# Mixture-of-experts return of a six-stage decoder: the last expert scatters into its own table, the other experts' rows are added on VectorE ahead of it

## The chip, the cores and the metric

The kernel runs on one core of a Trainium2 chip. A core has TensorE (PE: matmuls; its weight loads are shown as PEld), VectorE (DVE), ScalarE (ACT), GpSimd (POOL) and SyncE (SP, which here only starts DMAs), with SBUF as working memory and eight PSUM banks (`bank`) for matmul results. Each engine runs its own list of instructions in order and waits on semaphores. DMAs started by SP go through one queue, the indirect ones by POOL through another, and all run on the same 16 DMA engines.

The metric is the device time of one execution in microseconds (us). The kernel before takes 1265.55 us, the median of three runs (1264.61 to 1268.59).

## The reference, cut to what matters

Six stages follow each other, each `x = layernorm(x + stage(x))`: linear attention, cross attention, a gated feed-forward, a rotary-like attention, a second cross attention, and a mixture of experts. `x` is 32 blocks of 128 tokens by 128 features, float32. The change concerns the last stage:

```python
# 8 experts, top 2, xf: 4096 tokens x 128, P = 8192 pairs (token, choice), capacity 1281
k_probs, k_idx = jax.lax.top_k(probs, K)              # two different experts per token
k_probs = k_probs / jnp.sum(k_probs, axis=-1, keepdims=True)
...
buf = jnp.zeros((E, capacity, H), x.dtype).at[flat_e, slot].add(dispatched)
h = jax.nn.silu(jnp.einsum('ech,ehf->ecf', buf, w1))
out_buf = jnp.einsum('ecf,efh->ech', h, w2)
pair_out = out_buf[flat_e, slot] * keep[:, None].astype(x.dtype)
combined = jnp.sum(pair_out.reshape(N, K, H) * k_probs[..., None], axis=1)
return combined.reshape(B, T, H) + x                  # and the caller: layernorm(x + this)
```

So the last layer norm is taken of `2 x + pair 0 + pair 1`. The two choices of a token are two different experts, so each expert holds at most one pair of a token.

## The kernel before, in words

Everything is written by hand, with explicit semaphores; no scheduler and no pool moves an instruction. Each stage is a set of five programs (one per engine) that yield at fixed points, and `merged` (a fixed list) says in which order the stages' pieces are put behind each other on every engine. For the last stage, `mixture`, all that matters here is its last piece, which stands after everything else on each engine.

**Tables in HBM.** `slots` has a row for each of 8 x 1320 expert slots: 128 features, the number of the pair that sits in it, and its weight. `pairs` has a row for each of the 2 x 4096 pairs: the gated outputs. Both are filled with defaults at the start of the program, in `linear_attention` (L1076 to 1084): SP sends four DMAs of each from two SBUF tiles, `L0a_void` and `L0a_zero`, 9.5 MB in all. They are needed only in the fifth stage, where `dispatch` (L269 to 282) waits for the semaphore `filled`.

**The experts.** For each expert `e` SP loads its 1320 rows into `xg[.., e % 3, ..]`. The rows go in three chunks (4, 4 and 3 groups of 120 rows), 24 steps `k` in all. A step is: PE transposes (`gathered`), ACT and DVE split the result into a high and a low part (`higher`, `lower`), PE multiplies with w1 (`hidden`), ACT takes the silu, PE multiplies with w2 (`output`), and DVE multiplies with the gate weights into `yo` (`gated`, L1801 to 1809). POOL then scatters each group of 120 rows by an indirect DMA into `pairs`, at the pair numbers that stand in `xg` (L1664 to 1671); each adds 16 to `back[e % 3]`.

**The end ("the tail").** SP waits until the scatters of the last three experts have landed (L1639), then loads for each of eight groups `c` of four token blocks the two rows of every token, `ab[:, c % 4, 0]` and `ab[:, c % 4, 1]`, 256 KB each (`gather`, L1642 to 1645). Four groups are loaded at once, and the others follow one by one, each after the output of group `c - 4` has been sent, since `ab` has four buffers. PE sums in PSUM with three float32 matmuls of 128x512 per group (L1745 to 1747): `idn2` (twice the identity) times `xs`, and the identity times each of the two pair tiles. DVE takes the layer norm's statistics (L1824 to 1830), POOL computes scale and shift (L1675 to 1683), ACT applies them (L1785), and SP sends the group out (L1651). PSUM banks 2 to 5 are used in turn, so that PE's group `c` also waits for ACT's group `c - 4`.

## Time and profile before

| | |
|---|---|
| median of three runs | 1265.55 us |
| the profiled execution | 1263.84 us, its span 1262.1 us |
| mean granted TensorE clock | 0.938 of full speed |
| busy: PE, DVE, ACT, POOL | 1071.3, 705.9, 627.5, 585.0 us |
| DMA moved | 47.43 MB, mean 38 GB/s |

The span is the stretch from the first to the last instruction of the profiled execution; 1.74 us of its time lie outside. A row of a list says when something started (us from the span's start), how long it took, on which engine and line of the kernel, what it wrote and read, how often, and in brackets how long the engine had been idle and what ended that. "issue" there means that nothing which the profile shows was waited for. `SPq` and the like are the parts of an engine that start DMAs or handle semaphores. A float32 matmul stands as two records (x2).

### The profile page before, as it was taken

What the parts mean: (1) busy time and instruction counts of PE and PEld (TensorE: products, weight loads), DVE (VectorE), ACT (ScalarE), POOL (GpSimd) and SP (SyncE); (2) the same over time, 40 slices, a digit from 0 to 9 for tenths busy, and PEclk for the clock granted to TensorE, in tenths of its full rate; (3) what the DMA queues carried; (4) which work ended last, traced back from release to release, by engine and by line L of the source; (5) the groups of instructions that cost most, each with busy time, mean ns of one, the idle gap of its engine ahead of it and who ended that gap; (6) DMA issues with size and microseconds to landing.
All of it is one profiled execution on the core that took longest, in us unless ns stands there. A gap on an engine that the chain in (4) does not pass through costs nothing.

```text
span 1262.1 us, 31873 instructions
## 1 busy us (share of the span) xinstructions
PE 1071.3 (85%) x12052; PEld 831.7 (66%) x12052; DVE 705.9 (56%) x1992; ACT 627.5 (50%) x1467; POOL 585.0 (46%) x1107
## 2 busy tenths in 40 slices
PE   5899989999889999999788988788878722999955
PEld 4788856666668888888656655566555522999942
DVE  2576756887754464455556665578888850211203
ACT  3566636777633333333266676566655511444413
POOL 1444434775520000011357775446777773466643
PEclk9899959999989999999889999999999965999978
DMA  8500003000000000000000000040111104122224
GB/s 259 169 3 2 3 9 109 15 15 15 3 16 1 1 1 1 1 1 1 13 11 2 2 2 2 8 153 24 36 42 38 32 26 78 36 55 36 57 91 134
DMA packets 44826, 47.43 MB, mean 38 GB/s; under 512 B 7466, under 2 KB 37957, under 8 KB 43300
## 3 DMA queue, kind: packets, MB, share of 16 engines
q1 hardware_dynamic: 39092, 38.32, 11.0%
q0 software_dynamic: 4864, 6.08, 1.7%
q8 instruction: 99, 1.62, 0.5%
q10 hardware_dynamic: 720, 0.98, 0.2%
q14 instruction: 51, 0.42, 0.1%
HBM read 25.42 MB, written 21.45 MB: 37 GB/s over the span
## 4 chain that ended last, share of the span: by engine, by line
PE 59%; DVE 17%; issue 10%; ACT 6%; POOL 5%; DMA 2%; ACTq 0%; POOLq 0%; SPq 0%; DVEq 0%
PE bank L35 18%; PE bank L1722 6%; PE bank L352 4%; DVE L1x_nmax L655 4%; DVE L0x_nmax L655 3%; PE bank L1141 3%; PE bank L842 2%; PE bank L1162 2%; PE bank L878 2%; PE bank L373 2%; PE bank L838 2%; POOL slots L280 2%; PE bank L1423 2%; PE bank L1171 1%; ACT L1a_probs L917 1%
## 5 line engine op out<-in xcount | busy, mean ns | idle before, releaser
L1669 POOL DMA_INDIRECT pairs<-L1f_yo,L1f_xg x88 | 87.9, 998 | 75.5 <-DVE L1f_yo L1806 50.4
L35 PE MATMUL bank<-L0f_a_high,L0f_h_high 128*128 128x512 f32 x256 | 102.1, 399 | 3.8 <-DVE L0f_a_low L28 3.8
L1370 POOL TENSOR_TENSOR L0f_vare<-L0f_mv,C_eps 128x4 f32<-128x4 f32 x8 | 2.2, 277 | 217.1 <-DVE L0f_mv L1530 217.1
L655 DVE TENSOR_REDUCE L0x_nmax<-bank 128x4 bf16<-128x512 f32 x128 | 81.3, 677 | 38.3 <-PE bank L373 38.3
L35 PE MATMUL bank<-L0f_a_high,L0f_h_low 128*128 128x512 f32 x256 | 100.6, 393 | 0.0
L35 PE MATMUL bank<-L0f_a_low,L0f_h_high 128*128 128x512 f32 x256 | 100.5, 392 | 0.0
L655 DVE TENSOR_REDUCE L1x_nmax<-bank 128x4 bf16<-128x512 f32 x128 | 81.2, 678 | 26.1 <-PE bank L373 26.1
L516 ACT ACTIVATE L1x_probs<-bank 128x512 f32<-128x512 f32 x128 | 73.0, 603 | 21.7 <-PE bank L357 21.7
L516 ACT ACTIVATE L0x_probs<-bank 128x512 f32<-128x512 f32 x128 | 73.0, 602 | 19.0 <-PE bank L357 18.9
L1722 PEld LDWEIGHTS bank<-L1f_w,L1f_hid 128*120 128x120 f32 x704 | 80.0, 183 | 1.0
L1722 PE MATMUL bank<-L1f_w,L1f_hid 128*120 128x128 f32 x704 | 80.6, 273 | 0.0
L1806 DVE TENSOR_TENSOR L1f_yo<-bank,L1f_xg 120x512 f32<-120x512 f32 (+1 forms) x24 | 15.5, 647 | 105.2 <-PE bank L1722 105.2
L280 POOL DMA_INDIRECT slots<-C_xs,L1r_idx x64 | 64.1, 1002 | 19.4 <-issue 17.1
L917 ACT ACTIVATE L1a_probs<-bank 128x512 f32<-128x512 f32 x128 | 66.3, 610 | 2.4 <-PE bank L842 2.3
L1561 DVE SCALAR_TENSOR_TENSOR L0f_a<-bank,L0f_sh,L0f_gate 128x512 f32<-128x512 f32 x32 | 23.9, 747 | 76.8 <-PE bank L35 40.7
L1237 ACT ACTIVATE L0a_ex<-bank,L0a_lnm 128x256 f32<-128x256 f32 x128 | 50.2, 475 | 22.6 <-PE bank L1141 22.6
L1763 ACT CAST L1f_x_high<-bank 128x480 fp32r<-128x480 f32 (+1 forms) x24 | 12.7, 527 | 94.7 <-PE bank L1698 94.7
L35 PEld LDWEIGHTS bank<-L0f_a_high,L0f_h_high 128*128 128x128 f32 x256 | 48.5, 189 | 16.8 <-DVE L0f_a_low L28 7.2
L780 POOL TENSOR_TENSOR L1a_xs<-C_xs,L1a_sc 128x256 f32<-128x256 f32 x64 | 50.9, 816 | 16.7 <-PE bank L852 16.5
L352 PE MATMUL bank<-L1x_qm,L1x_kT 32*128 32x512 f32 x256 | 37.9, 659 | 23.8 <-DVE L1x_nmax L655 23.8
L1771 ACT ACTIVATE L1f_hid<-bank 128x480 f32<-128x480 f32 (+1 forms) x96 | 51.3, 539 | 12.3 <-PE bank L35 8.8
L1491 ACT ACTIVATE L0f_a<-bank,L0f_sh 128x512 f32<-128x512 f32 x32 | 22.1, 690 | 69.3 <-PE bank L35 69.3
(305 smaller groups left out, 3118.6 us busy)
## 6 DMA issues: line engine op xcount, KB each, us to landing
slots<-L0a_void SPq DMA_DIRECT2D x4, 1340.6 KB, 17.8
L1f_xg<-slots SPq DMA_DIRECT2D x8, 670.3 KB, 6.0
pairs<-L0a_zero SPq DMA_DIRECT2D x4, 1024.0 KB, 18.8
L1f_w<-in_e SPq DMA_DIRECT2D x2, 2048.0 KB, 10.7
L1f_ab<-pairs SPq DMA_DIRECT2D x16, 256.0 KB, 3.7
L0x_c<-in_ctx SPq DMA_DIRECT2D x32, 64.0 KB, 1.9
L1x_c<-in_ctx SPq DMA_DIRECT2D x32, 64.0 KB, 2.2
C_xs<-C_xs SPq DMA_DIRECT2D x32, 64.0 KB, 1.8
```

The lines of the kernel that those rows point to most:

```text
L35: mm = pe.matmul(out, w.bitcast(F32R), x.bitcast(F32R), start=start and k == 0, stop=stop and k == 2)
L280: pool.indirect_dma_start(rt.parts[2], bass.IndirectOffsetOnAxis(ap=rt.idx[:, k, n:n + 1], axis=0), core.xs[:, n, k, :], None, bounds_chec ...
L352: pe.matmul(bank_of("keys", t, g), kT[rows, t % 4, :], qm[rows, t % 4, :, :], start=True, stop=False, skip_group_check=True)
L516: act.activation(probs[:, t % 2, 4 * g:4 * g + 4, :], bank_of("keys", t, g), ACT.Exp, scale=float(DK) ** -0.5).then_inc(s_ex, 1)
L655: dve.tensor_reduce(nmax[:, m % 2, 32 * g:32 * g + 4], bank_of("rows", m, g).rearrange("p (h k) -> p h k", k=P), AX_X, ALU.max, negate=Tru ...
L780: pool.tensor_tensor(xs[:, a % 2, k], heads, sc[:, k], ALU.mult).then_inc(s_xs, 1)
L917: act.activation(probs[:, t % 2, 4 * r:4 * r + 4, :], p_st[r][:, :], ACT.Exp, scale=float(2 * DK) ** -0.5).then_inc(s_ex, 1)
L1141: mm = pe.matmul(out, lhs, rhs, start=(part % 2 == 0), stop=(part % 2 == 1), skip_group_check=True)
L1237: ins = act.activation(ex[:, z % 2, r, :], p_z[r][:, 0:2 * P], ACT.Exp, bias=lnm[:, :])
L1669: pool.indirect_dma_start(parts[3], bass.IndirectOffsetOnAxis(ap=at, axis=0), yo[0:TS, e % 2, t, :], None, bounds_check=TOP_K * NB * P - 1 ...
L1722: mm = pe.matmul(p[6 + k % 2][0:TS, t * P:(t + 1) * P], hid[:, k % 2, f, t * TS:(t + 1) * TS], w2_s[:, e, f, :], start=(f == 0), stop=(f = ...
L1771: act.activation(hid[:, k % 2, f, 0:n], p[2 + f][:, 0:n], ACT.Silu).then_inc(s_si, 1)
```

## The change

- The program has one more table, `finals`, with one row per token (4096), filled with zeros at the start by two more DMAs of 1 MB each from `L0a_zero`. `dispatch`, and SP ahead of the third stage's loads, wait for 160 on `filled` where `dispatch` waited for 128.
- The last expert's POOL scatters go to `finals`. The row is the pair number modulo 4096, computed by two small DVE instructions (`last_rows`) ahead of step 21's `gated`.
- SP waits for the scatters of experts 5 and 6 only, then loads both pair tiles of each group from `pairs`; groups 4 to 7 follow as DVE has read the buffer of group `c - 4`.
- DVE adds them in place, `xs = 2 xs + ab0`, then `xs = xs + ab1` (`summed_ahead`), groups 0 to 3 between `gated` of step 22 and of step 23 (the last), groups 4 to 7 behind step 23.
- After that, and after the last expert's scatters, SP loads one tile per group, from `finals`. PE sums with two matmuls per group: the identity times `xs`, which waits only for DVE's sum, and the identity times the `finals` tile. `idn2` is gone.

```diff
             g = rt.group_of(n)
             first, count = rt.GROUPS[g]
             if n == first:
-                pool.wait_ge(core.filled, 128)
+                pool.wait_ge(core.filled, 160)
                 pool.wait_ge(rt.ready, rt.n_ready)
                 pool.wait_ge(rt.s_ix, 2 * g + 2)
                 pool.wait_ge(rt.twice[g % 3], 16 * count * (g // 3 + 1))
...
         yield
         for t in STEPS:
             if t == 6:
-                table, returns, filled = fills
+                table, returns, last_returns, filled = fills
                 sp.wait_ge(blank, 6)
                 for n in range(4):
                     sp.dma_start(table[:, 22 * n:22 * n + 22, :], void[0:120, :, :]).then_inc(filled, 16)
                     sp.dma_start(returns[:, 16 * P * n:16 * P * n + 16 * P], zero[:, :]).then_inc(filled, 16)
+                for n in range(2):
+                    sp.dma_start(last_returns[:, 16 * P * n:16 * P * n + 16 * P], zero[:, :]).then_inc(filled, 16)
             yield
 
     def gpsimd(pool):
...
 
     def sync(sp):
         before.tiles_free(sp)
+        sp.wait_ge(core.filled, 160)
         for dst, src in ((raw[0], w1), (raw[1], w2), (w3_s[:, :, :], w3),
                          (so[:, :], s_out.partition_broadcast(P)), (sh[:, :, :], s_hidden)):
             sp.dma_start(dst, src).then_inc(consts[0], 16)
...
                 sp.wait_ge(back[e % 3], 16 * NT * (e // 3))
             sp.dma_start(xg[0:TS, e % 3, :, :],
                          parts[0][e].rearrange("(t p) d -> p t d", p=TS)).then_inc(gl[e % 3], 16)
-        for e in range(E - 3, E):
+        for e in (E - 3, E - 2):
             sp.wait_ge(back[e % 3], 16 * NT * (e // 3 + 1))
-
-        def gather(c):
+        for c in range(NC):
+            if c >= 4:
+                sp.wait_ge(s_su, 2 * (c - 3))
             for k in range(TOP_K):
                 sp.dma_start(ab[:, c % 4, k, :, :],
                              parts[1][k, :, 4 * c:4 * c + 4, :]).then_inc(al[c % 4], 16)
 
+        def gather(c):
+            sp.dma_start(ab[:, c % 4, 0, :, :], parts[4][:, 4 * c:4 * c + 4, :]).then_inc(al[c % 4], 16)
+
+        sp.wait_ge(s_su, 2 * NC)
+        sp.wait_ge(back[(E - 1) % 3], 16 * NT * ((E - 1) // 3 + 1))
         for c in range(4):
             gather(c)
         for c in range(NC):
...
         for e in range(E):
             for q, (t0, n) in enumerate(CHUNK):
                 pool.wait_ge(s_ev, NQ * e + q + 1)
+                last = e == E - 1
+                if last:
+                    pool.wait_ge(s_row, 2)
                 for t in range(t0, t0 + n):
-                    at = xg[0:TS, e % 3, t, P:P + 1].bitcast(I32)
-                    pool.indirect_dma_start(parts[3], bass.IndirectOffsetOnAxis(ap=at, axis=0),
-                                            yo[0:TS, e % 2, t, :], None, bounds_check=TOP_K * NB * P - 1,
+                    at = row[0:TS, t:t + 1] if last else xg[0:TS, e % 3, t, P:P + 1].bitcast(I32)
+                    pool.indirect_dma_start(parts[5 if last else 3], bass.IndirectOffsetOnAxis(ap=at, axis=0),
+                                            yo[0:TS, e % 2, t, :], None,
+                                            bounds_check=(1 if last else TOP_K) * NB * P - 1,
                                             oob_is_err=False).then_inc(back[e % 3], 16)
         for c in range(NC):
             b = c % 2
...
             output(k)
 
         for c in range(NC):
-            pe.wait_ge(al[c % 4], 32 * (c // 4 + 1))
+            pe.wait_ge(s_su, 2 * (c + 1))
             if c >= 4:
                 pe.wait_ge(s_ln, lo + CT * (c - 3))
             else:
                 pe.wait_ge(s_si, F * STEPS)
-            if c == 0:
-                pe.wait_ge(s_pr, 1)
             out = p[2 + c % 4][:, :]
-            pe.matmul(out, idn2[:, :], xs[:, 4 * c:4 * c + 4, 0, 0:P], start=True, stop=False)
-            pe.matmul(out, idn[:, :], ab[:, c % 4, 0, :, :], start=False, stop=False)
-            pe.matmul(out, idn[:, :], ab[:, c % 4, 1, :, :], start=False, stop=True).then_inc(s_z, 1)
+            pe.matmul(out, idn[:, :], xs[:, 4 * c:4 * c + 4, 0, 0:P], start=True, stop=False)
+            pe.wait_ge(al[c % 4], 32 * NC // 4 + 16 * (c // 4 + 1))
+            pe.matmul(out, idn[:, :], ab[:, c % 4, 0, :, :], start=False, stop=True).then_inc(s_z, 1)
 
         yield
 
...
                               xg[0:TS, e % 3, t0:t0 + n, P + 1:ROW].broadcast_to([TS, n, P]),
                               ALU.mult).then_inc(s_ev, 1)
 
+        def last_rows():
+            pair = xg[0:TS, (E - 1) % 3, :, P:P + 1].bitcast(I32).rearrange("p t o -> p (t o)")
+            dve.wait_ge(gl[(E - 1) % 3], 16 * ((E - 1) // 3 + 1))
+            dve.tensor_scalar(past[0:TS, :], pair, float(NB * P), -float(NB * P), ALU.is_ge, ALU.mult).then_inc(s_row, 1)
+            dve.wait_ge(s_row, 1)
+            dve.tensor_tensor(row[0:TS, :], past[0:TS, :], pair, ALU.add).then_inc(s_row, 1)
+
+        def summed_ahead(c):
+            x = xs[:, 4 * c:4 * c + 4, 0, 0:P]
+            dve.wait_ge(al[c % 4], 32 * (c // 4 + 1))
+            dve.scalar_tensor_tensor(x, x, 2.0, ab[:, c % 4, 0, :, :], ALU.mult, ALU.add).then_inc(s_su, 1)
+            dve.wait_ge(s_su, 2 * c + 1)
+            dve.tensor_tensor(x, x, ab[:, c % 4, 1, :, :], ALU.add).then_inc(s_su, 1)
+
         lower(0)
         lower(1)
         for k in range(STEPS):
             if k + 2 < STEPS:
                 lower(k + 2)
+            if k == STEPS - NQ:
+                last_rows()
             gated(k)
+            if k >= STEPS - 2:
+                for c in range(4):
+                    summed_ahead(4 * (k - STEPS + 2) + c)
 
         for c in range(NC):
             b = c % 2
...
     chunks = out.rearrange("(c t) p d -> c t p d", t=CT)
     slots = nc.dram_tensor("slots", (8 * 1320, P + 2), F32, kind="Internal").ap()
     pairs = nc.dram_tensor("pairs", (2 * NB * P, P), F32, kind="Internal").ap()
+    finals = nc.dram_tensor("finals", (NB * P, P), F32, kind="Internal").ap()
     parts = (slots.rearrange("(e s) d -> e s d", e=8), pairs.rearrange("(k p t) d -> k p t d", k=2, p=P),
-             slots, pairs)
+             slots, pairs, finals.rearrange("(p t) d -> p t d", p=P), finals)
     core.filled = core.tiles.sem("tables_filled")
 
     l0a = linear_attention(core, "L0a", "left", d["x"], d["w_qkvo0"], d["b_qkv0"], d["b_o0"], d["feat_norm"],
                            d["own_head"], d["ident"],
                            (slots.rearrange("(p n) d -> p n d", p=120), pairs.rearrange("(p n) d -> p (n d)", p=P),
-                            core.filled))
+                            finals.rearrange("(p n) d -> p (n d)", p=P), core.filled))
     l0x = softmax_attention(core, "L0x", "right", [bank[k] for k in (0, 2, 3, 4, 5, 6, 7, 1)], AfterLinear(l0a),
                             d["ctx"], d["w_qkvo1"], d["b_qkv1"], d["b_o1"], d["group_rows"])
     l0a.tiles.free()
```

What stands on DVE behind the last weight-side `lower`, first before, then in the change (L1806 is `gated` before, L1816 in the change; L1831 and L1833 are the two instructions of `summed_ahead`):

```order
L28 TENSOR_TENSOR L1f_x_low<-bank,L1f_x_high 128x360
L1806 TENSOR_TENSOR L1f_yo<-bank,L1f_xg 120x512 x2
L1806 TENSOR_TENSOR L1f_yo<-bank,L1f_xg 120x384
```

```order
L28 TENSOR_TENSOR L1f_x_low<-bank,L1f_x_high 128x360
L1824 TENSOR_SCALAR L1f_past<-L1f_xg 120x11
L1826 ISA L1f_row<-L1f_xg,L1f_past 120x22
L1816 TENSOR_TENSOR L1f_yo<-bank,L1f_xg 120x512 x2
L1831 SCALAR_TENSOR_TENSOR C_xs<-C_xs,L1f_ab 128x4x128
L1833 TENSOR_TENSOR C_xs<-C_xs,L1f_ab 128x4x128
...
L1816 TENSOR_TENSOR L1f_yo<-bank,L1f_xg 120x384
L1831 SCALAR_TENSOR_TENSOR C_xs<-C_xs,L1f_ab 128x4x128
L1833 TENSOR_TENSOR C_xs<-C_xs,L1f_ab 128x4x128
```

Two small instructions stand ahead of step 21's `gated`, eight additions (four such pairs) stand between the `gated` of steps 22 and 23, and eight more behind it.

What SP starts in the tail, before and in the change (`L1f_xg` are the experts' rows, `L1f_ab` the pair tiles, `L1f_y` the result):

```order
L1637 DMA L1f_xg<-slots 120x11x130 x8
L1644 DMA L1f_ab<-pairs 128x512 x8
L1651 DMA out<-L1f_y 128x4x128
L1644 DMA L1f_ab<-pairs 128x512 x2
L1651 DMA out<-L1f_y 128x4x128
```

```order
L1640 DMA L1f_xg<-slots 120x11x130 x8
L1648 DMA L1f_ab<-pairs 128x512 x16
L1652 DMA L1f_ab<-finals 128x512 x4
L1660 DMA out<-L1f_y 128x4x128
L1652 DMA L1f_ab<-finals 128x512
L1660 DMA out<-L1f_y 128x4x128
```

All sixteen loads from `pairs` now stand ahead of the first load that depends on the last expert, and the last expert's loads are eight where there were sixteen.

## Rows read from the trace of the kernel before

**Rows 1.** The page's first line: span and instructions.
```profile
span 1262.1 us, 31873 instructions
```

**Rows 2.** Chain that ended last, in the tail: start us, us, what.
```profile
1219.15 2.27 DMA pairs<-L1f_yo,L1f_xg
1221.51 0.34 SPq L1644
...
1225.14 2.08 PE bank L1745 x2
1227.21 1.61 PE bank L1746 x2
1228.82 0.87 PE bank L1747 x2
...
1234.88 0.51 SPq L1644
1235.43 3.84 DMA L1f_ab<-pairs
```

**Rows 3.** DVE in order of time: statistics of groups 0, 1, 4 and 7.
```profile
1229.72 0.89 DVE L1824 BATCH_NORM_STATS2 L1f_stats<-bank 128x6 f32<-128x128 f32 x4 [16.72 <-PE bank L1747]
1232.29 0.89 DVE L1824 BATCH_NORM_STATS2 L1f_stats<-bank 128x6 f32<-128x128 f32 x4 [1.20 <-PE bank L1747]
...
1242.19 0.89 DVE L1824 BATCH_NORM_STATS2 L1f_stats<-bank 128x6 f32<-128x128 f32 x4 [3.37 <-PE bank L1747]
...
1249.96 0.89 DVE L1824 BATCH_NORM_STATS2 L1f_stats<-bank 128x6 f32<-128x128 f32 x4 [1.20 <-PE bank L1747]
```

**Rows 4.** DVE in order of time: the `gated` of steps 22 and 23.
```profile
1209.82 0.69 DVE L1806 TENSOR_TENSOR L1f_yo<-bank,L1f_xg 120x512 f32<-120x512 f32 x1 [4.80 <-PE bank L1722]
1212.44 0.56 DVE L1806 TENSOR_TENSOR L1f_yo<-bank,L1f_xg 120x384 f32<-120x384 f32 x1 [1.93 <-PE bank L1722]
```

**Rows 5.** POOL in order of time: experts 6 and 7 scattering.
```profile
1201.87 1.00 POOL L1669 DMA_INDIRECT pairs<-L1f_yo,L1f_xg  x1 [0.30 <-issue]
...
1211.34 1.00 POOL L1669 DMA_INDIRECT pairs<-L1f_yo,L1f_xg  x1 [0.59 <-issue]
...
1216.55 1.00 POOL L1669 DMA_INDIRECT pairs<-L1f_yo,L1f_xg  x1 [0.30 <-issue]
...
1219.15 1.00 POOL L1669 DMA_INDIRECT pairs<-L1f_yo,L1f_xg  x1 [0.30 <-issue]
```

**Rows 6.** DVE by form: a float32 instruction on two SBUF tiles of 128x512.
```profile
L28 DVE TENSOR_TENSOR L0f_a_low<-L0f_a,L0f_a_high 128x512 fp32r<-128x512 f32 x64 | 45.6, 712 | 2.2
```

**Rows 7.** The tile `L1f_ab`: its loads, from issue to landing.
```profile
DMA to landing us min/median/max: 2.7/3.7/6.1
```

**Rows 8.** Stretches of the tail: busy time of each engine, then clock, DMA share, GB/s.
```profile
1225.00:1229.00 4.00, 3.86 (x5) 1.70 (x6) 0.00 (x0) 0.00 (x0) 0.00 (x0) 0.55 0.97 331
1229.00:1237.50 8.50, 8.40 (x20) 3.42 (x18) 4.08 (x28) 3.01 (x8) 4.25 (x11) 1.00 0.27 79
1237.50:1239.30 1.80, 0.00 (x0) 0.00 (x0) 1.28 (x9) 1.29 (x4) 0.73 (x5) 1.00 0.96 294
```

**Rows 9.** POOL in order of time, fifth stage: one indirect DMA of `dispatch`.
```profile
1032.90 0.97 POOL L280 DMA_INDIRECT slots<-C_xs,L1r_idx  x1 [0.30 <-issue]
```

**Rows 10.** DVE in order of time, same moment: instructions that read two SBUF tiles.
```profile
1033.16 0.19 DVE L598 SCALAR_TENSOR_TENSOR L1r_far<-L1r_eq,L1r_io 128x32 f32<-128x32 f32 x1
...
1033.60 0.19 DVE L600 TENSOR_TENSOR L1r_o<-L1r_far,L1r_i 128x32 f32<-128x32 f32 x1
```

**Rows 11.** Stretches at the start, while and after the tables are filled.
```profile
20.00:40.00 20.00, 17.26 (x278) 14.45 (x279) 11.05 (x26) 11.80 (x39) 4.84 (x10) 1.00 0.97 292
50.00:55.00 5.00, 1.69 (x9) 1.69 (x9) 1.12 (x4) 0.63 (x3) 0.63 (x2) 0.60 0.13 47
```

**Rows 12.** PE in order of time, first stage: the instruction behind the gap.
```profile
53.31 0.37 PE L1181 MATMUL bank<-L0a_xb,C_idn 128*128 128x128 f32 x1 [3.70 <-issue]
```

**Rows 13.** The page's DMA queues: packets, MB, share of the 16 engines.
```profile
q8 instruction: 99, 1.62, 0.5%
```

5 lines of the change are left out of this document (2 added, 3 removed).

## The prediction

> **What bounds the kernel now.** I read the page first: a span of 1262.1 us in a profiled execution of 1263.84 [rows 1]. Then, since the change works at the end, the chain of waits from 1190 us on, and then DVE and POOL in order of time there. In the chain [rows 2] you should see that the last indirect scatter starts at 1219.15 and is followed by 2.27 us of landing; the loads of the pair rows wait for exactly this, and PE starts only at 1225.14. The tail has three limits in turn. Groups 0 to 3 are bounded by PE: statistics of group 1 come 2.57 us behind group 0 [rows 3], which is three matmuls at some 0.86 us each; the first ones are slow (2.08 and 1.61 against 0.87 [rows 2]), with a granted clock of 0.55 between 1225 and 1229, mostly the lower level, 1.2 GHz, after TensorE had idled, and of 1.00 behind it [rows 8]. Group 4 is bounded by a loop through SP: group 0's statistics at 1229.72, scale, output, then the load of group 4 at 1234.88, whose second half lands 3.84 us behind 1235.43 [rows 2]; statistics of group 4 at 1242.19. Then PE again, to the statistics of group 7 at 1249.96 [rows 3]. What follows them (aggregation, POOL, ACT, output, barrier) takes 1262.1 - 1249.96 = 12.1 us, and the change leaves it alone. So the question is when group 7's statistics start.
>
> **When the tail may start.** In the change, two things come ahead of the first `finals` load: the last scatter, and DVE's sixteen additions. Expert 6's last scatter starts at 1201.87 [rows 5], so it has landed by about 1204.1 (the 2.27 again), and the sixteen loads from `pairs` begin there: beside the matmuls of expert 7, where the DMA engines have little to do. At 331 GB/s while loads run [rows 8], 256 KB is 0.8 us, so groups 0 to 3 (2 MB) are there by 1204.1 + 2.7 [rows 7] + 6.4 = 1213.2, the first at about 1208.
>
> An addition reads two SBUF tiles of 128x512 float32. The nearest row is the subtraction of that shape, 0.712 us [rows 6]; chained instructions on DVE follow each other with some 0.03 us (0.22 us from one 0.19 us instruction to the next: 1033.16 to 1033.60 is two of them [rows 10]). Eight cost 8 x 0.74 = 5.9 us. Step 22's `gated` ends at 1209.82 + 0.69 = 1210.51 [rows 4]. Groups 0 to 3 are summed until 1216.4, with each load there ahead of its turn. Only then comes step 23's `gated`, which before stood at 1212.44: PE is done by then and does not wait for it, but POOL does. It ends at 1216.4 + 0.56 = 1217.0. POOL before started its next scatter 0.83 us behind `gated`'s end (1210.51 to 1211.34 [rows 4, 5]), so the last three start at 1217.8 where they started at 1216.55: 1.3 us late. This is the price of the order on DVE; its cover was the four scatters of step 22 (1211.34 to 1216.55), and the eight additions outlast it. The last scatter lands at 1219.15 + 1.3 + 2.27 = 1222.7. DVE's second eight run until 1217.0 + 5.9 = 1222.9; their loads are started as the buffers come free, from about 1212, and the last pair (1216.4 + 0.5 + 2.7 + 0.8 = 1220.4) is there in time. So SP starts at about 1223.0 instead of 1221.5: **1.5 us lost**. The bounds: 0 if the additions took at most 0.5 us each, and 4.8 us if each of the last seven scatters were held by a 0.7 us addition (below).
>
> **The Trainium skill against this.** The indirect DMAs beside DVE instructions with two SBUF inputs took 0.97 us, and the DVE instructions 0.19 us [rows 9, 10]: neither is longer than elsewhere. "SBUF — State Buffer", section "SBUF: two separate sides", of the Trainium skill says that VectorE with two SBUF inputs and a GpSimd operation that reads SBUF shut each other out for a whole instruction. By that rule POOL's scatters and the additions would take turns; by the rows they do not, though there the DVE instructions were four times shorter. I go by the rows and keep the rule as a rival.
>
> **The tail itself.** One load of 256 KB per group instead of two. The first pair took 1225.14 - 1221.51 = 3.6 us from SP's start, with 0.4 us for the second start, so one tile needs about 3.0: PE starts on it at 1226.0. The product of `xs` for group 0 is already done then (it needs only DVE's sum), so one slow matmul (2.0) leads to statistics at 1228.1, before 1229.72: 1.6 gained. Group 1 has two matmuls, at the low clock in most of their time (1.6 + 1.3): 1231.0. Groups 2 and 3 have two at full clock, 1.72 each: 1232.7 and 1234.5. From a group's statistics to the start of the next load that it frees took 5.16 us (1229.72 to 1234.88 [rows 2, 3]); they are spread over DVE, POOL, ACT and SP one after the other, so that each of these has less than 1.9 us of work per group and hides beside PE, just. From there the tile needs 3.0 to 3.8 (before: 3.84 for the second of two, with an output ahead of it), I take 3.5, and one matmul 0.9. So group c + 4 follows group c by 9.6 us, which the chain before had at 12.5 (1229.72 to 1242.19). Group 4: 1237.7. Group 5: 1240.6. Group 6: 1242.3. Group 7: 1234.5 + 9.6 = 1244.1, with up to 0.8 more if the clock falls where PE now waits between groups; it did not in the 1.8 us gap before [rows 8]. I take half of that: 1244.5, before 1249.96. **Gain 5.4 us**, all costs of the paragraph before included. From 7.5 (3.0 us for a tile, full clock at once, nothing lost ahead) down to 3.5 (3.8 us, low clock at the end, SP 1 us later).
>
> **The start of the program.** 2.1 MB more are written to HBM, behind the other 9.5. At 292 GB/s [rows 11] that is 7.2 us more of full DMA engines; before, they were nearly idle from 50 to 55 us (share 0.13). The first stage has its data by then, and SP's new wait stands in front of the third stage's loads, over 100 us later, so both cost nothing. But something else travels there: the instruction blocks, 99 of them, 16 KB each [rows 13]. In [rows 12] PE sits idle for 3.70 us, with no semaphore to blame, just as the fill ends, and the clock afterwards is at 0.60 for that stretch [rows 11]. I read this as PE having run out of instructions because a block was held up by the fill. "Runtime: NRT & Kernel Launch", section "Instruction fetch mechanics", of the Trainium skill has it that fetching is mostly hidden; this row speaks against it, since nothing else released PE. A longer fill could hold up this block longer, or the next. The blocks are 16 KB for some 250 instructions (99 for PE's 24,104 records), and at 278 matmuls and 279 weight loads in 20 us [rows 11] one lasts about 9 us, more at the low clock; the next request after the gap thus falls near the end of the longer fill and has time. I take 0, with bounds from +7.2 us (the block comes only once the queue is empty) to -3.7 (the block happens to come early, and the gap goes).
>
> **Nothing** I count for: the two small instructions of `last_rows` (DVE sat idle for 4.80 us ahead of a step's `gated` [rows 4]), POOL's scatter to another table (same form), the missing `idn2` instruction.
>
> **Sum.** 1263.84 - 5.4 = 1258.4 for an execution like the profiled one, which was 1.7 below the median of the runs; against the median 1265.55 - 5.4 = **1260.2 us**.
>
> **Rivals.**
> 1. *The fill holds PE's instructions up longer.* For it: the gap of 3.70 us at the end of the fill; against it: PE ran through the thirty us of full DMA ahead of it with no such gap, so blocks do get through. The price is up to 7.2 us, and some 1 to 2 us more at the low clock behind it. It decides from 5.4 us on; in full, 1265.55 - 5.4 + 7.2 + 2 = 1269.4, slower. Halfway, no change.
> 2. *Additions and scatters take turns.* Seven scatters are each held for up to one addition of 0.7 us, and SP starts 4.8 us late instead of 1.5: 1260.2 + 3.3 = 1263.5; if DVE loses up to 1.0 us in three additions as well, 1266. For it speaks nothing in the rows, against it [rows 9, 10]. This is the rule of the Trainium skill's page on SBUF.
> 3. *PE's clock stays low through the tail*, since it now has a third less to do: then a group costs 3.4 us in place of 1.72. Group 3 would come 3.7 us later, and its own matmul 0.8: 1260.2 + 4.5 = 1264.7, no change. Against it: PE is at work without a pause from 1226 to 1234.5, about what brought the clock back before.
> 4. *The gap at the fill shrinks*, and the low clock behind it with it: 1260.2 - 5 = 1255.
>
> **Chances.** Forecast 0.60 (its own range 1258 to 1262.5), rival 1 0.14 (half of it slower), rival 2 0.10, rival 3 0.08, rival 4 0.08. About 0.3% (3.8 us) is what a measurement of this kernel can tell from no change. Faster by more: 0.52 of the forecast's 0.60, all of rival 4 and a little of the others, 0.62. Slower: half of rival 1, and what is left of rival 2, 0.10. Same: 0.28. The range that holds 8 of 10 reaches from rival 4's side to the middle of rival 1: 1256 to 1266.5.
>
> **What would show it.** In the trace of the changed kernel: additions of 0.7 us without idle time; step 23's `gated` ending 6.5 us behind step 22's; the last scatter 1.3 us late and SP's first `finals` load some 1.5 us later than before; the statistics of groups 0 and 7 at 1.6 and 5.4 us less. Wrong would be: scatters of more than 1.0 us or more than 0.3 us apart (rival 2), a granted clock well under 1.00 from 1230 on (rival 3), and everything shifted already at 70 us (rivals 1 and 4).

## The result, and the profile after

| | before | changed |
|---|---|---|
| median, 4 executions of each side by side | 1267.03 us (1264.61 to 1268.59) | 1252.52 us (1251.36 to 1256.98) |
| ratio, with its 95% interval | | 0.9894 [0.9862, 0.9925] |
| the profiled execution, mean granted clock | 1263.84 us, 0.938 | 1251.36 us, 0.951 |
| median of all executions of the case | 1263.26 us (88) | 1257.46 us (16) |

The first comparison has the change 14.5 us faster, where 5.4 were forecast, and its median lies below the range's end of 1256. The last row is what the later runs made of it: 5.8 us. How both can be so is what the experiments are about. Ratios and intervals, here and below, leave out executions that lie over 1.5% above the fastest of their kernel (11 of the 88 of before, 2 of the 16 of the changed kernel), while medians leave out none, so a gap between medians can be larger than the ratio beside it.

The page's first line, of the changed kernel:

```profile
span 1249.2 us, 31842 instructions
```

The span is 12.9 us shorter [rows 1]. To see where, take one instruction ahead of the tail that both kernels have, `gated` of step 22: it starts at 1209.82 before [rows 4] and at 1201.06 in the changed kernel. So 8.8 us were there before the tail began, and 4.1 us are the tail's. DVE in order of time in the changed kernel (start us, us, engine, line, what, idle time in brackets; L1816 is `gated` of steps 22 and 23, L1831 and L1833 the additions, L1853 the statistics of groups 0, 1, 3, 4 and 7):

```profile
1201.06 0.69 DVE L1816 TENSOR_TENSOR L1f_yo<-bank,L1f_xg 120x512 f32<-120x512 f32 x1 [4.80 <-PE bank L1735]
1201.67 0.68 DVE L1831 SCALAR_TENSOR_TENSOR C_xs<-C_xs,L1f_ab 128x512 f32<-128x512 f32 x1
...
1206.37 0.69 DVE L1833 TENSOR_TENSOR C_xs<-C_xs,L1f_ab 128x512 f32<-128x512 f32 x1
1206.98 0.55 DVE L1816 TENSOR_TENSOR L1f_yo<-bank,L1f_xg 120x384 f32<-120x384 f32 x1
...
1209.05 0.69 DVE L1831 SCALAR_TENSOR_TENSOR C_xs<-C_xs,L1f_ab 128x512 f32<-128x512 f32 x1 [0.19 <-DMA L1f_ab<-pairs]
...
1211.72 0.69 DVE L1831 SCALAR_TENSOR_TENSOR C_xs<-C_xs,L1f_ab 128x512 f32<-128x512 f32 x1 [1.26 <-DMA L1f_ab<-pairs]
...
1213.91 0.69 DVE L1833 TENSOR_TENSOR C_xs<-C_xs,L1f_ab 128x512 f32<-128x512 f32 x1
1219.55 0.89 DVE L1853 BATCH_NORM_STATS2 L1f_stats<-bank 128x6 f32<-128x128 f32 x4 [4.95 <-PE bank L1758]
1222.97 0.89 DVE L1853 BATCH_NORM_STATS2 L1f_stats<-bank 128x6 f32<-128x128 f32 x4 [2.04 <-PE bank L1758]
...
1226.62 0.89 DVE L1853 BATCH_NORM_STATS2 L1f_stats<-bank 128x6 f32<-128x128 f32 x4 [0.34 <-PE bank L1758]
1229.10 0.89 DVE L1853 BATCH_NORM_STATS2 L1f_stats<-bank 128x6 f32<-128x128 f32 x4 [1.10 <-PE bank L1758]
...
1237.11 0.89 DVE L1853 BATCH_NORM_STATS2 L1f_stats<-bank 128x6 f32<-128x128 f32 x4 [0.34 <-PE bank L1758]
```

Read here: step 23's `gated` comes without idle time, 5.9 us behind step 22's; the additions follow each other but for two waits, 1.45 us in all; group 7's statistics start 36.05 us behind step 22's `gated`, where before it was 1249.96 - 1209.82 = 40.14 [rows 3, 4].

The last scatters on POOL, beside those additions (before they took 1.00 each [rows 5]):

```profile
1202.58 1.37 POOL L1681 DMA_INDIRECT finals<-L1f_yo,L1f_row  x1 [0.59 <-issue]
1204.25 1.02 POOL L1681 DMA_INDIRECT finals<-L1f_yo,L1f_row  x1 [0.30 <-issue]
...
1208.36 1.37 POOL L1681 DMA_INDIRECT finals<-L1f_yo,L1f_row  x1 [0.42 <-issue]
1210.04 1.30 POOL L1681 DMA_INDIRECT finals<-L1f_yo,L1f_row  x1 [0.30 <-issue]
1211.64 1.00 POOL L1681 DMA_INDIRECT finals<-L1f_yo,L1f_row  x1 [0.30 <-issue]
```

The chain that ended last, from the last addition on (start us, us, what):

```profile
1213.91 0.70 DVE C_xs L1833
1214.61 0.02 issue
1214.63 2.77 DMA L1f_ab<-finals
1217.40 0.04 issue
1217.44 2.08 PE bank L1758 x2
1219.52 1.71 PE bank L1756 x2
...
1229.57 0.39 SPq L1660
1229.96 0.04 issue
1230.00 4.19 DMA L1f_ab<-finals
```

SP's first load now waits for DVE, not for a scatter as in [rows 2]. The tail by stretches (stretch, its length, busy time and count of PE, of PE's weight loads, DVE, ACT and POOL, then granted clock, DMA share, GB/s):

```profile
1217.00:1221.00 4.00, 3.56 (x4) 1.51 (x5) 1.34 (x9) 0.00 (x0) 0.00 (x0) 0.50 0.50 174
1221.00:1227.00 6.00, 6.00 (x13) 2.53 (x11) 3.06 (x20) 2.40 (x7) 3.71 (x11) 0.81 0.29 78
1227.00:1238.00 11.00, 7.25 (x16) 2.41 (x14) 5.87 (x39) 6.63 (x18) 6.53 (x17) 1.00 0.58 173
```

The clock is at the lower level, 1.2 GHz, while PE starts on the tail. Here it stays there until 1223.2, 5.8 us behind PE's start on the `finals` tiles and into group 2's work; before, it rose at 1228.6, 3.5 us behind PE's start and still in group 0's (0.55 up to 1229 and 1.00 behind it [rows 8]).

Now the 8.8 us ahead of the tail. Counted from ScalarE's first instruction, the two profiled executions are within 0.2 us of each other at 93 us, and 8.7 apart at 189; from there to 1190 us they stay 8.7 to 8.8 apart. The same stretch in both, first before, then the changed kernel:

```profile
160.00:190.00 30.00, 23.98 (x199) 16.20 (x197) 14.56 (x31) 8.71 (x28) 9.55 (x22) 0.56 0.03 9
```

```profile
160.00:190.00 30.00, 22.41 (x316) 16.01 (x319) 19.43 (x43) 13.92 (x43) 11.41 (x25) 0.94 0.13 40
```

It is the hand-over from the first attention (L0a) to the cross-attention (L0x). The program there is the same in both kernels, word for word; PE's records in the stretch are 199 matmuls at a granted clock of 0.56 in one and 316 at 0.94 in the other. In the trace of before the clock is at 1.2 GHz from 163.6 us on for 30.7 us; in the changed kernel from 168.5 for 3.4 us.

Two theories. **A**: the change itself keeps the clock up there, by what it shifts at the start. **B**: executions of either kernel differ there by chance, and the change is worth its tail alone.

### The profile page after: what moved, and what is told of

The parts are those of the page before. It is cut to its first block, busy times and chain, and to the rows that moved or that the text cites. A ratio compares the mean times of both kernels' runs of the same rounds, so it can differ in the third digit from the quotient of the medians.

```text
span 1249.2 us, 31842 instructions
## 1 busy us (share of the span) xinstructions
PE 1050.0 (84%) x12005; PEld 822.3 (66%) x12036; DVE 717.2 (57%) x2009; ACT 626.6 (50%) x1467; POOL 585.7 (47%) x1107
## 4 chain that ended last, share of the span: by engine, by line
PE 58%; DVE 18%; issue 10%; ACT 6%; POOL 4%; DMA 2%; ACTq 0%; POOLq 0%; SPq 0%; DVEq 0%
PE bank L35 19%; PE bank L1735 6%; PE bank L352 4%; DVE L1x_nmax L655 4%; DVE L0x_nmax L655 3%; PE bank L1143 3%; PE bank L842 2%; PE bank L1164 2%; POOL slots L280 2%; PE bank L373 2%; PE bank L1426 2%; ACT L1a_probs L917 2%; PE bank L838 2%; PE bank L878 2%; PE bank L1173 1%
## 5 line engine op out<-in xcount | busy, mean ns | idle before, releaser
L1681 POOL DMA_INDIRECT pairs<-L1f_yo,L1f_xg x77 | 76.9, 999 | 69.1 <-DVE L1f_yo L1816 47.4
L1816 DVE TENSOR_TENSOR L1f_yo<-bank,L1f_xg 120x512 f32<-120x512 f32 (+1 forms) x24 | 15.5, 647 | 103.0 <-PE bank L1735 103.0
L280 POOL DMA_INDIRECT slots<-C_xs,L1r_idx x64 | 64.1, 1002 | 19.4 <-issue 17.1
L1564 DVE SCALAR_TENSOR_TENSOR L0f_a<-bank,L0f_sh,L0f_gate 128x512 f32<-128x512 f32 x32 | 23.9, 747 | 76.8 <-PE bank L35 56.8
```

The source lines that it names most:

```text
L280: pool.indirect_dma_start(rt.parts[2], bass.IndirectOffsetOnAxis(ap=rt.idx[:, k, n:n + 1], axis=0), core.xs[:, n, k, :], None, bounds_chec ...
L1681: pool.indirect_dma_start(parts[5 if last else 3], bass.IndirectOffsetOnAxis(ap=at, axis=0), yo[0:TS, e % 2, t, :], None, bounds_check=(1 ...
```

## Experiments, first four: the parts of the change

All four ran on one chip beside 31 executions of the kernel before, whose median was 1263.71 us. Each expectation says itself which theory would make what of the run. Medians are of 10 executions each.

**e1, the fill alone.** The kernel before with the two added fill transfers and the waits for 160; nothing else of the change.

```diff
+                for n in range(2):
+                    sp.dma_start(last_returns[:, 16 * P * n:16 * P * n + 16 * P], zero[:, :]).then_inc(filled, 16)
...
-                pool.wait_ge(core.filled, 128)
+                pool.wait_ge(core.filled, 160)
```

> The kernel before with nothing but the table finals added: two more fills of 1 MB at the start and the two waits for 160; nobody reads the table. Where the 12.9 us went: 8.7 us of the profiled difference lie between 161 and 190 us, where TensorE's clock was at the lower level for 30.7 us before and for 3.4 us after, and 4.1 us lie in the tail. Theory A (the longer fill shifts the first stage so that the clock does not stay low at the hand-over to the second stage): 1267.0 - 9 = 1258, and the trace shows 0.9 or more for the clock from 160 to 190 us. Theory B (the clock there is luck of each execution and has nothing to do with the change): the median stays within 3 us of before, or lies between. Theory C (the fill costs time): 1267 or more.

Measured: 1265.48 us (1254.55 to 1272.56), ratio 1.0031 [0.9993, 1.0069]. The part of the change that acts ahead of the hand-over makes nothing faster: it is 1.8 us slower by the medians, with "no change" just inside the interval. This speaks against A. Its profile alone would have spoken for A: the granted clock from 155 to 200 us is 1.00. But that execution (1254.55) is the fastest of the ten, and the median is not where A had it. B's "within 3 us of before" came true; theory C, that the fill costs time, stays open.

**e2, the added fill later.** The changed kernel; the two added transfers go out at step 20 of L0a, not at step 6.

```diff
+            if t == 20:
                 for n in range(2):
                     sp.dma_start(last_returns[:, 16 * P * n:16 * P * n + 16 * P], zero[:, :]).then_inc(filled, 16)
```

> The changed kernel with the two fills of finals sent 14 steps later in the first stage, so that the fill at the start is that of the kernel before. Theory A: the 9 us at the hand-over are lost again, 1252.5 + 9 = 1261.5, only the tail's 4 to 5 us stay. Theory B: 1252.5 or the same as before's luck, with no link to the fill. In both cases the tail from step 22's gating to the statistics of group 7 takes 36.0 us as in the changed kernel.

Measured: 1255.66 us (1248.62 to 1262.14), ratio 0.9932 [0.9896, 0.9968]. That lies between A's 1261.5 and B's 1252.5, so the median decides nothing. The profiled execution (1260.46 us) has a clock of 0.62 at the hand-over, and its tail took 35.60 us, close to the 36.0 of both theories.

**e3, the loads of groups 4 to 7 earlier.** The changed kernel; SP starts the load of group c + 4 once PE has read the buffer of group c, ahead of waiting for that group's output.

```diff
         for c in range(NC):
+            if c + 4 < NC:
+                sp.wait_ge(s_z, c + 1)
+                gather(c + 4)
             sp.wait_ge(s_ln, lo + CT * (c + 1))
             sp.dma_start(x_out[c].rearrange("t p d -> p t d"), y_t[:, c % 2, :, :]).then_inc(stored[c % 2], 16)
-            if c + 4 < NC:
-                gather(c + 4)
```

> The changed kernel, but SP starts the load of group c+4 from finals as soon as PE has summed group c, ahead of the output of group c. The trace of the changed kernel shows groups 4 to 7 bounded by this loop through SP (group 3's statistics at 1226.62, group 7's at 1237.11). If so, groups 4 to 7 follow PE at 1.72 us each: group 7 at 1226.6 + 4 x 1.72 = 1233.5, 3.6 us less than the changed kernel, 1249. If the output transfers or POOL's chain bound them instead: 0 to 1.5 us less.

Measured: 1256.95 us (1252.08 to 1261.97), ratio 0.9957 [0.9925, 0.9988]. In its profile group 7's statistics start 33.64 us behind step 22's `gated` (1213.98 to 1247.62), where the changed kernel has 36.05. So the load loop of the second four groups held 2.4 us (2.1 against the mean of the five profiles that have this tail unedited, below), of the 3.6 that were forecast. Groups 4 and 5 now follow at 1.71 and 1.72 us, but group 6 at 2.67 and group 7 at 2.11: on SP the load of group 5 still stands behind the output of group 0, that of group 6 behind the output of group 1, and so on.

**e4, step 23 earlier on DVE.** The changed kernel with two groups' additions ahead of step 23's `gated` instead of four, and SP's `finals` loads let go one by one from the fifth group's additions on.

```diff
-        sp.wait_ge(s_su, 2 * NC)
...
         for c in range(4):
+            sp.wait_ge(s_su, 2 * (c + 5))
             gather(c)
...
-            if k >= STEPS - 2:
-                for c in range(4):
-                    summed_ahead(4 * (k - STEPS + 2) + c)
+            if k == STEPS - 2:
+                summed_ahead(0)
+                summed_ahead(1)
+            if k == STEPS - 1:
+                for c in range(2, NC):
+                    summed_ahead(c)
```

> The changed kernel with two edits ahead of the first load from finals: step 23's gating comes behind two groups of additions instead of four, so POOL is not kept waiting, and SP waits only for the additions that free the buffer it loads. The trace of the changed kernel has the last scatter landed at about 1213.9 and the last addition at 1214.6. If scatters and additions are the two limits: the first load starts at 1212.6 to 1213.9 instead of 1214.6, 0.7 to 2 us less. If the additions of groups 2 to 7 slow POOL's scatters (1.37 and 1.30 us instead of 1.00 were seen beside them), 0 to 0.7 us.

Measured: 1260.78 us (1249.56 to 1267.45), ratio 0.9952 [0.9908, 0.9996]. In its profile the tail took 35.06 us (1213.86 to 1248.92), 1.0 less than the changed kernel (0.6 less than that mean), where 0.7 to 2 were forecast. It begins earlier, then meets the same loop.

For the question of A or B these four weigh by what they share. Up to 1190 us e3 and e4 are the changed kernel, instruction by instruction, and yet both lost at the hand-over what the changed kernel had won. The stretches at the two hand-overs, L0a to L0x and L1a to L1x, in the profile of e3:

```profile
155.00:200.00 45.00, 38.11 (x401) 26.67 (x402) 23.23 (x49) 16.36 (x49) 12.79 (x27) 0.62 0.19 54
795.00:845.00 50.00, 42.41 (x538) 28.82 (x537) 26.30 (x62) 22.79 (x68) 17.56 (x44) 0.76 0.04 11
```

And the single executions of the call spread over 24 us for before and over 10 to 18 us for the four variants, where the four of each side in the first comparison had spread over 4 and 6. So theory B, with a second place of the same kind near 800 us; still argued from single profiles, so the next experiments test it.

## Experiments, next four: repeat, and hold the clock

They ran on a second chip, beside 30 executions of before with median 1261.93 us.

**n1, the changed kernel again.**

> The changed kernel once more, unchanged. Theory B (the change is worth 5 us, nearly all of it in the tail, and the rest of the 14.5 us of the first result came from how often TensorE's clock was granted at 1.2 GHz for some 31 us at the hand-over from L0's attention to its cross-attention in few runs): over many runs the median stands 4 to 6 us under before's, a ratio of 0.995 to 0.997, and single runs spread over 10 us or more as before's do. Theory A (the change itself keeps the clock up at that hand-over): the ratio is 0.989 again, 13 to 15 us under before, and the profiled execution has no 31 us at the low clock between 155 and 200 us.

Measured over 12 executions: 1259.49 us (1244.62 to 1268.04), ratio 0.9963 [0.9917, 1.0008]. That is 2.4 us under before by the medians, less than B's 4 to 6, and the interval holds both B's numbers and no change; it does not hold A's 0.989. The two hand-overs in its profile:

```profile
155.00:200.00 45.00, 37.09 (x488) 27.16 (x491) 27.88 (x61) 20.47 (x62) 16.17 (x36) 0.81 0.23 75
795.00:845.00 50.00, 42.26 (x556) 29.16 (x560) 27.17 (x66) 24.10 (x72) 17.15 (x43) 0.76 0.07 20
```

The same program as the first profile of the changed kernel, 0.81 where that had 0.96, and 0.76 where that had 1.00. Theory A is dead: the change cannot hold what it does not hold in its own second profile.

**n3 and n4, the clock held.** What PE does ahead of the hand-over, in the kernel before (PE in order of time; L1180 is L0a's output product):

```profile
162.50 0.49 PE L1180 MATMUL bank<-L0a_w,L0a_oT 128*128 128x128 f32 x2 [1.79 <-DVE L0a_oT L1292]
...
169.14 0.77 PE L1180 MATMUL bank<-L0a_w,L0a_oT 128*128 128x128 f32 x2 [1.32 <-ACT C_xs L1242]
```

The pipeline drains, and PE stands idle for 1.79 and 1.32 us, the same in the changed kernel. n3 (before) and n4 (the changed kernel) fill these spells with matmuls on the identity whose products nobody reads:

```diff
+def keep_warm(pe, core, out, times):
+    for _ in range(times):
+        pe.matmul(out[:, 0:P], core.idn_b[:, :], core.idn_b[:, :], start=True, stop=True, skip_group_check=True)
...
+            if t in (NB - 1, NB):
+                pe.wait_ge(s_kc, t)
+                keep_warm(pe, core, p_kv, 20 if t < NB else 14)
+            if t == NB + 1:
+                keep_warm(pe, core, p_kv, 10)
             if live(t - 2):
                 output(t - 2)
...
+            if t == lo + NB + 2:
+                since(pe, s_pt, t - 2)
+                keep_warm(pe, core, p_pv, 12)
             if live(t - 3):
                 output(t - 3)
```

> The kernel before, with 44 matmuls on the identity into a free bank ahead of the last three output products of L0's attention and 12 ahead of the last of L1's attention, where TensorE otherwise stands idle for 1.8, 1.3, 0.9 and 0.9 us; their products are read by nobody. If those idle spells are what makes the clock fall for 31 us: single runs spread over less than half of before's 24 us, the mean granted clock is above 0.943 in every run, and the median is 5 to 9 us under before's (1255 to 1259). If the clock falls for another reason (the work after the hand-over, or an event outside the core): spread and median stay as before's, within 2 us, and the profile shows a low spell at 155 to 200 us or at 800 to 840 us in some 2 executions of 3.

> The changed kernel with the same 56 matmuls. If they hold the clock: spread as small as the kernel before with them has, and the difference of the two medians is the change by itself, 4 to 6 us by theory B and 13 to 15 us by theory A. If they don't hold it: spread of 10 us or more, and the difference of the two still 4 to 6 us by theory B.

Measured: n3 1254.60 us (1249.89 to 1261.27, 12 executions), ratio 0.9962 [0.9929, 0.9994]; n4 1249.80 us (1248.26 to 1254.87, 7 executions), ratio 0.9911 [0.9874, 0.9948]. PE in n4 (L1025 is the added work, L1191 the output product), then its two hand-overs:

```profile
156.98 1.29 PE L1025 MATMUL bank<-C_idn_b 128*128 128x128 bf16 x20 [0.61 <-DVE L0a_kvm L1300]
158.17 0.49 PE L1191 MATMUL bank<-L0a_w,L0a_oT 128*128 128x128 f32 x2
...
161.75 0.94 PE L1025 MATMUL bank<-C_idn_b 128*128 128x128 bf16 x14
163.24 0.46 PE L1191 MATMUL bank<-L0a_w,L0a_oT 128*128 128x128 f32 x2 [0.55 <-ACT C_xs L1258]
```

```profile
155.00:200.00 45.00, 38.96 (x632) 28.59 (x634) 31.66 (x74) 25.76 (x75) 18.92 (x43) 1.00 0.26 80
795.00:845.00 50.00, 44.98 (x666) 32.01 (x667) 32.47 (x74) 29.68 (x88) 22.11 (x45) 0.88 0.28 103
```

The granted clock of these stretches in every profile of the case:

| kernel | 155 to 200 us | 795 to 845 us |
|---|---|---|
| before, changed, e1 | 0.66, 0.96, 1.00 | 1.00, 1.00, 0.76 |
| e2, e3, e4 | 0.62, 0.62, 0.62 | 0.90, 0.76, 0.76 |
| n1, n2 | 0.81, 0.77 | 0.76, 0.76 |
| with `keep_warm`: n3, n4, m1, m2, m3, m4 | 1.00 six times | 0.90, 0.88, 0.87, 0.86, 0.90, 0.86 |

So at the first hand-over the fall of the clock hangs on the idle spells: filled, the clock stayed at full level in six profiles of six, where without it one of eight had that. The spells alone don't settle it. All eight have them (1.79 or 1.80, and 1.32 or 1.33 us), e1 too, where the clock never fell. In five (before, e2, e3, e4, n1) it fell between 0.2 us before and 1.1 us behind the end of the first spell and stayed down for 17.1 to 34.1 us; in the changed kernel and n2 it fell 6 and 10 us behind that end, for 3.4 and 20.5 us. What decides this no run shows.

What it costs can be read exactly, since the same ScalarE instructions stand in every trace. From 150 to 189 us (by the trace of before, counted from ScalarE's first instruction) e1 and all six held profiles need 10.3 us less than before, the changed kernel 9.0, n1 4.5 and n2 2.9 less, and e2, e3 and e4 1.5 to 1.6 us more. So this one place moves an execution by up to 12 us. From 775 to 860 us the changed kernel needs what before needs, e2 3.7 us more, and e1, e3, e4, n1 and n2 8.1 more; the six held ones need 3.7 to 5.6 more. Of n3's expectation the median held (7.3 us lower; by the ratio 4.8, with an interval from 0.8 to 9.0); the spread was 11.4 us against 22.0, just over the half that was set, and two executions had a mean clock of 0.941, under the 0.943 that was set. At the second place twelve matmuls are not shown to help. The long low spell of five of the eight profiles without them (23.9 us, 0.76 in the table) is in none of the six, but none of the six is free of low clock there either (10.2 to 13.7 us), as before and the changed kernel are. Spells of 0.68 and 1.14 us just ahead were not filled; whether they count was not tried.

With the first place held, the change by itself: 1254.60 - 1249.80 = 4.8 us between medians, 5.2 +- 2.8 between means. B's 4 to 6.

**n2, three edits together** (e2, e3 and e4 in one kernel).

> The changed kernel with three edits of the earlier runs together: the fill of the finals table at step 20 instead of 6, SP's load of group c + 4 of the finals table as soon as TensorE has done with group c, and the first loads of that table let go after the fifth to eighth addition instead of all eight. If the gains add: the tail from group 0's statistics to group 7's is 14.8 us instead of 17.6 (run e3) and starts 0.7 us earlier behind the first addition (run e4), and the later fill gives 1 to 2.5 us at the start: 4.5 to 6 us under the changed kernel, so 9 to 11 us under before, a ratio of 0.991 to 0.993. If the loads of the tail only crowd each other (earlier ones slow the ones beside them): the tail gives 1.5 us or less and the median is within 3 us of the changed kernel's.

Measured: 1255.88 us (1247.06 to 1264.81, 12 executions), ratio 0.9968 [0.9929, 1.0007]: 3.6 us under n1, not 4.5 to 6. Its tail took 33.36 us (1207.43 to 1240.79), so the tail's part came (n1 has 35.68, from 1211.84 to 1247.52), and the rest did not.

## Experiments, last four: with the clock held

A third chip, 23 executions of before, median 1262.93 us.

> The kernel of n2 (late fill, early loads, loads let go after the fifth addition) with the 56 matmuls on the identity of n4. By the additions of theory B: n4's 1249.8 us less the tail's gain of n2 (35.4 us from the first addition to group 7's statistics in the changed kernel, 32.8 in n2, so 2.6) less 0 to 2 for the later fill: 1245 to 1248, and 15 to 17 us under the kernel before. If the later fill gives nothing once the clock is held and the tail's gain is lost to another wait: 1249 to 1251.

> n4 with the one edit of e3: the load of group c + 4 goes out when TensorE is done with group c. The tail from group 0's statistics to group 7's is 14.8 us instead of 17.0 (n4), so 1247 to 1248. If the clock's spells, not the tail, made e3's lower number: 1250, n4's own.

> n4 with the one edit of e2: the finals table is filled from step 20. If the fill of ten transfers costs TensorE 1 to 2.6 us at the start: 1247 to 1249. If e2's lower number was a matter of which clock spells fell into its runs: 1250, and the profile's first 90 us are within 0.5 us of n4's.

> The kernel before with the two added fill transfers and the 56 matmuls: n3 with the fill. If the fill costs what e1 against before made of it, 1 us: 1255 to 1256.5 against n3's 1254.6. If it costs nothing: n3's median within 1 us. If it costs 2.6 us, as e2 against the changed kernel made of it: 1257.

| | median us (executions) | ratio to before |
|---|---|---|
| m1: n4 + e2 + e3 + e4 | 1246.83 (6) | 0.9894 [0.9848, 0.9941] |
| m2: n4 + e3 | 1247.75 (6) | 0.9891 [0.9842, 0.9940] |
| m3: n4 + e2 | 1252.29 (12) | 0.9942 [0.9911, 0.9974] |
| m4: n3 + e1 | 1257.07 (12) | 0.9964 [0.9935, 0.9994] |

**m1** and **m2** came as the additions of B had it. DVE in m2, the statistics of groups 0, 4, 5 and 7:

```profile
1219.84 0.89 DVE L1868 BATCH_NORM_STATS2 L1f_stats<-bank 128x6 f32<-128x128 f32 x4 [5.18 <-PE bank L1773]
...
1228.20 0.89 DVE L1868 BATCH_NORM_STATS2 L1f_stats<-bank 128x6 f32<-128x128 f32 x4 [0.34 <-PE bank L1773]
1229.92 0.89 DVE L1868 BATCH_NORM_STATS2 L1f_stats<-bank 128x6 f32<-128x128 f32 x4 [0.34 <-PE bank L1773]
...
1234.84 0.89 DVE L1868 BATCH_NORM_STATS2 L1f_stats<-bank 128x6 f32<-128x128 f32 x4 [0.94 <-PE bank L1773]
```

Group 4 now follows group 0 by 8.4 us instead of 9.6 and group 5 needs no wait for a load: PE's two matmuls, 1.72 us per group, bound the groups up to 5. m1, `gated` of steps 22 and 23 and the statistics of groups 0 and 7:

```profile
1200.24 0.69 DVE L1832 TENSOR_TENSOR L1f_yo<-bank,L1f_xg 120x512 f32<-120x512 f32 x1 [4.81 <-PE bank L1751]
1203.50 0.55 DVE L1832 TENSOR_TENSOR L1f_yo<-bank,L1f_xg 120x384 f32<-120x384 f32 x1
1217.60 0.89 DVE L1872 BATCH_NORM_STATS2 L1f_stats<-bank 128x6 f32<-128x128 f32 x4 [4.12 <-PE bank L1774]
...
1232.97 0.89 DVE L1872 BATCH_NORM_STATS2 L1f_stats<-bank 128x6 f32<-128x128 f32 x4 [0.94 <-PE bank L1774]
```

Its tail is 32.7 us, where the kernel before had 40.1. m1 and m2 are the fastest of the case, some 15 to 16 us under before by the medians (13 to 14 by the ratios); the two cannot be told apart.

What is left of the loop stands in m2 on SP's queue, and then on PE, for group 6:

```profile
1227.73 0.39 SPq L1677 DMA_DIRECT2D out<-L1f_y  x1
1228.16 0.51 SPq L1666 DMA_DIRECT2D L1f_ab<-finals  x1
...
1231.36 1.13 PE L1773 MATMUL bank<-L1f_ab,C_idn 128*128 128x512 f32 x2 [0.61 <-DMA L1f_ab<-finals]
```

PE's last matmul on that buffer ended at 1226.45, so the load waited 1.7 us more, for the output of group 1 ahead of it.

**m3** missed both expectations: 2.5 us over n4 (across two chips), not under it. So a gain by the late fill is not shown, and e2's lower number needs another reason. **m4** is 2.5 us over n3 by the medians (1.2 by the means, across two chips), e1 1.8 over before. These two would have the fill cost 1 to 2.5 us; m3 against n4 has it the other way round, by 2.5. So a cost is not shown. The profiles lean to a small cost: at 93 us from ScalarE's first instruction the eight kernels with the added fill at step 6 are 2.7 us earlier than the profile of before in the mean, the six without it (before itself, n3, and those with the late fill) 4.1 us. But single ones lie from 0.2 us later to 4.3 earlier with it, and from 0 to 5.1 earlier without.

## Why the prediction was right and wrong

By its own steps, counted from step 22's `gated` where that is the fair zero:

- *Additions of 0.74 us, step 23 some 6.5 us behind step 22.* 0.66 us from one to the next, 5.9 us behind. Right, a little less.
- *Last scatter 1.3 us late.* 1211.64 - 1201.06 = 10.58 us against 9.33 before: 1.25 late. The sum was right, by two errors that cancelled: the additions took 0.6 us less, and the last three scatters 3.67 us instead of 3.00.
- *Additions and scatters side by side (the row), or in turns (rival 2).* The scatters beside 0.69 us additions took 1.02 to 1.37 us, beside 0.19 us instructions 0.97 [rows 9]; the additions did not grow (0.68 to 0.69 beside scatters, 0.69 behind the last of them). The rule of the Trainium skill ("SBUF — State Buffer", section "SBUF: two separate sides"), that such a pair shuts each other out for a whole instruction, is borne out in part: POOL alone pays, and 1.1 us over seven scatters (0.44 + 0.67), not 0.7 for each. Rival 2 was right in kind, at about a fourth of its size.
- *SP's first load 1.5 us later.* 13.57 us against 11.69: 1.9. Mis-sized, since DVE waited 1.45 us for loads of groups 5 and 6, which the text had "there in time". DVE, not the scatter, sets the start.
- *Group 0 1.6 us earlier.* 18.49 us against 19.90: 1.4.
- *Groups 1 to 3.* Group 3 comes 7.07 us behind group 0, forecast 6.4: the low clock reached into group 2, rival 3 in small.
- *Group c + 4 follows group c by 9.6 us.* Group 4 by 9.55; group 7 by 10.49, since its load landed in 4.19 us instead of 3.5.
- *Gain in the tail 5.4 us.* 4.1 in this pair of profiles. Step 22's `gated` to group 7's statistics in all of them: 40.14, 39.94, 41.68, 41.22 for before, e1, n3 and m4 (mean 40.75); 36.05, 35.68, 35.60, 35.45, 35.74 for the changed kernel, n1, e2, n4 and m3 (mean 35.70). 5.0 us. The step stands. The 4.1 of the first pair and the 5.0 hang on the clock too: the low level ended 18.8 and 18.2 us behind step 22's `gated` in before and e1, but 21.3 and 21.0 behind it in n3 and m4, and 21.0 to 22.2 in the five of the changed tail. Against n3 and m4 alone, where it lasted as long, the tail's gain is 5.7 us.
- *The fill, 0.* Neither 0 nor a cost of 1 to 2.5 us is shown (above). The spell of 3.70 us for which nothing was waited before [rows 12] stood in the changed kernel as

```profile
47.02 0.66 PE L1164 MATMUL bank<-L0a_va,L0a_e 128*128 128x64 f32 x4 [2.90 <-issue]
...
56.94 0.27 PE L1183 MATMUL bank<-L0a_xb,C_idn 128*128 128x128 f32 x1 [0.84 <-issue]
```

  3.7 us again, in two pieces, one earlier and one later. Thirteen of the fourteen profiles have such a spell between 40 and 57 us, the longest of each 0.65 to 3.70 us, and at other places in executions of the same program. The DMA records in the traces bear out the reading that PE had run out of instructions: from 25 us on, the fourteen traces have nineteen such spells of over 0.5 us, all of them between 35 and 57 us, none in the 1190 us after, and each ends 1.2 to 1.6 us behind the landing of a 16 KB block of the instruction queue q8 (before: the block landed at 51.76, PE went on at 53.31). "Runtime: NRT & Kernel Launch", section "Instruction fetch mechanics", of the Trainium skill has fetching mostly hidden; beside the fill and at its end it was not, and from 57 us on no such spell stands in any trace.
- *The sum against the median, 1265.55 - 5.4 = 1260.2.* This is the step that failed, and with it the range. (The least gain of 3.5 gives 1262.0, where the forecast's own range has 1262.5; a slip that decides nothing.) It took everything outside the tail as the same from one execution to the next, because three executions lay within 4 us. They lay together by luck: of triples drawn at random from all executions of before, some 14 in 100 lie as close. 88 executions of before go from 1247.96 to 1273.25 us, with a median of 1263.26; the four of the first comparison (1264.61 to 1268.59) were in its upper half, and the four of the changed kernel (1251.36 to 1256.98) in the lower part of what it does (1244.62 to 1268.04). Drawn at random from all executions, four against four give a gap of 14.5 us or more some 3 times in 100: rare, and that those executions had something more in common stays open.

The place was to be seen in the profile: a granted clock of 0.56 for 30 us, from 1.1 us behind the first of two idle spells of PE on, in a stretch that the change does not touch. It stood in no rival, because the change does not touch it. But the forecast was of a time, and what an untouched stretch does next time belongs in a time's range: up to 12 us at the first hand-over, some 8 at the second. The mechanism and its size were right (5.4 forecast, 4.8 to 5.8 measured); by the twelve executions of n1 (median 1259.49) the forecast time, 1260.2, would have stood too. The 3.8 us that the prediction took as what a measurement can tell from no change were too few for four executions against four: two medians of four, both drawn from the executions of before, lie more than 3.8 us apart in some 40 draws of 100.

One more view of it. Over the 207 executions of the case whose clock is on record, one straight line with an offset per kernel says 8.8 us less for each 0.01 of mean granted clock, and leaves 2.0 us of scatter. Read at a clock of 0.937, before has 1263.3 us and n1 1258.3: 5.0 us. On the same line n3 and n4 lie 6.4 us apart, m4 and m3 5.3. This is a fit, not a measurement; it agrees with the held pair.

## What to carry to other kernels

Before you sum a gain against a median, look in the profile for stretches at the low clock behind a spell in which TensorE idled, above all where one stage hands over to the next: they may be there in one execution and gone in the next, and three executions that agree don't exclude it. Two experiments tell luck from effect: the same kernel again, and both kernels with the idle spell filled. And when a loop of loads bounds the end, let the load wait for the last reader of its buffer, not for the output that happens to stand ahead of it on the queue (some 2 us here, with an older output still ahead of it).

## What the hardware showed unexpectedly

- 56 small matmuls that compute nothing, put where TensorE idled for 0.9 to 1.8 us, made the kernel before 7.3 us faster by the medians (ratio 0.9962 [0.9929, 0.9994], which is 4.8 us). 44 of them kept the clock up at L0a's end, where 30.7 us at 1.2 GHz had cost 10.3 us in the profile of before.
- Whether the clock falls after such a spell differs between executions of one program: at the same idle times 3.4 us at the low level in one profile of the changed kernel, 17.1 in the next, 34.1 in e3, which is the same program there.
- GpSimd's indirect scatters grow from 1.00 to up to 1.37 us beside VectorE instructions with two SBUF inputs of 0.69 us, and those don't grow.
- With the DMA engines filled by table writes, TensorE ran out of instructions for up to 3.70 us. Nineteen such spells stand in fourteen traces, all before 57 us, and each ended 1.2 to 1.6 us behind the landing of a 16 KB instruction block.
